# Waits carried by the instructions of four engines in a four-stage transformer kernel

**Trace summary.** One profiled execution on the slowest core, in us unless ns is written; L12 is line 12 of the kernel. 1 busy time (PEld: TensorE's weight loads), 2 busy tenths in 40 slices (PEclk: granted clock), 3 DMA queues, 4 the chain that ended last, 5 costly groups with the idle time before them and its releaser, 6 DMA issues.

```text
span 132.5 us, 3638 instructions; the slowest of 8 cores (131.0 to 132.5 us)
## 1 busy us (share of the span) xinstructions
PE 118.0 (89%) x1007; PEld 86.3 (65%) x1014; DVE 107.4 (81%) x267; ACT 80.6 (61%) x164; POOL 31.4 (24%) x59
## 2 busy tenths in 40 slices
PE   4997999779699999999999995899599988899990
PEld 1342454245249568999984884757397877899990
DVE  4569999999979999986993997099489899965742
ACT  1400579985869543735587448732979858676720
POOL 4804350000500002201301004005200483244530
PEclk9999999999999999999999999999999999999999
DMA  2996989845000000004003106100420000000022
GB/s 67 204 305 230 230 191 264 208 151 157 9 0 0 5 0 2 5 0 77 7 0 48 33 0 58 28 0 0 45 35 0 0 5 2 2 5 0 0 79 79
DMA packets 5298, 8.39 MB, mean 63 GB/s; under 512 B 544, under 2 KB 3616, under 8 KB 5280
## 3 DMA queue, kind: packets, MB, share of 16 engines
q1 hardware_dynamic: 3648, 6.59, 17.4%
q0 software_dynamic: 1632, 1.57, 9.1%
HBM read 9.21 MB, written 0.52 MB: 73 GB/s over the span
## 4 chain that ended last, share of the span: by engine, by line
PE 42%; issue 18%; DVE 18%; ACT 8%; DMA 5%; POOL 4%; DVEq 2%; SPq 1%; ACTq 0%; POOLq 0%; another core or an unknown queue 0%
PE bank L1201 31%; PE bank L1237 7%; DMA xr<-L_attn_x 5%; DVE mask L826 5%; POOL ln_rs L372 2%; PE bank L1219 2%; DVE th_lo L932 1%; DVE g_tx L851 1%; PE bank L1364 1%; ACT q_s L514 1%; DVE ln_st L797 1%; POOL ln_nr L377 1%; DVE xr L790 1%; DVE q_a L887 1%; PE bank L1255 1%
## 5 line engine op out<-in xcount | busy, mean ns | idle before, releaser
L1237 PE MATMUL bank<-mask,table 128*32 128x512 bf16 (+1 forms) x432 | 25.2, 369 | 2.7 <-DVE mask L826 1.5
L826 DVE TENSOR_SCALAR mask<-idx,entry 128x2048 bf16<-128x2048 int16 (+1 forms) x36 | 24.5, 715 | 2.6 <-DMA idx<-gu_idx 2.5
L372 POOL TENSOR_TENSOR ln_rs<-ln_ve,minus_half 128x2 f32<-128x2 f32 x8 | 8.2, 1024 | 51.1 <-DVE ln_ve L805 51.1
L1237 PEld LDWEIGHTS bank<-mask,table 128*32 128x32 bf16 x432 | 10.2, 96 | 15.2 <-issue 8.3
L1201 PE MATMUL bank<-n_hi,tw 128*128 128x256 f32 x64 | 16.4, 293 | 2.7 <-DVE n_lo L817 1.7
L1201 PE MATMUL bank<-n_lo,tw 128*128 128x256 f32 x64 | 15.8, 282 | 0.0
L1201 PEld LDWEIGHTS bank<-n_hi,tw 128*128 128x128 f32 x64 | 12.2, 190 | 4.6 <-issue 4.6
L1201 PE MATMUL bank<-n_hi,fw_hi 128*128 128x256 f32 x44 | 13.3, 303 | 0.2 <-issue 0.2
L383 POOL TENSOR_TENSOR t_acc<-t_acc,t_sq 128x256 f32<-128x256 f32 x12 | 9.2, 770 | 17.1 <-ACT t_sq L559 16.6
L1201 PE MATMUL bank<-n_hi,fw_lo 128*128 128x256 f32 x44 | 12.4, 282 | 0.0
L1201 PE MATMUL bank<-n_lo,fw_hi 128*128 128x256 f32 x44 | 12.4, 282 | 0.0
(11 more groups left out here) (132 smaller groups left out, 287.8 us busy)
## 6 DMA issues: line engine op xcount, KB each, us to landing
idx<-gu_idx SPq DMA_DIRECT2D x4, 512.0 KB, 7.8
idx<-dn_idx SPq DMA_DIRECT2D x3, 512.0 KB, 4.6
q_b<-w_gu POOLq DMA_DIRECT2D x4, 256.0 KB, 5.8
idx<-gr_idx SPq DMA_DIRECT2D x2, 384.0 KB, 6.5
xr<-L_attn_x SPq DMA_DIRECT2D x2, 256.0 KB, 7.7
q_b<-w_pr POOLq DMA_DIRECT2D x2, 256.0 KB, 4.5
out<-xr SPq DMA_DIRECT2D x4, 128.0 KB, 1.8
qkw<-L_attn_Wq SPq DMA_DIRECT2D x1, 256.0 KB, 4.2
```

Of the source, the lines that this page charges most:

```text
L372: g.tensor_tensor(rs[k][:, tiles(b)], ve[k][:, tiles(b)], minus_half[:], ALU.pow).then_inc(ln_rs[k], 1)
L826: v.tensor_scalar(mask[n % MR][:, :, 0:w], idx[l % IR][:, 0:4 * w].rearrange("p (j w) -> p j w", w=w), entry[:, e:e + 1], None, ALU.is_equ ...
L1237: last = mm(lookup_bank(l)[j * QUAD:(j + 1) * QUAD, :], table[:, e, k, :], mask[n % MR][:, j, 0:w], start=(e, k) == (0, 0), stop=(e, k) == ...
```

**Timings so far.**

| | before |
|---|---|
| measured time | 133.56 us |
| profiled execution, span of the slowest core | 132.5 us |
| spans of the 8 cores | 131.0 to 132.5 us |
| TensorE busy | 118.0 us (89%), 1007 matmuls |
| VectorE busy | 107.4 us (81%), 267 instructions |
| ScalarE busy | 80.6 us (61%), 164 |
| GpSimd busy | 31.4 us (24%), 59 |
| mean granted TensorE clock | 1.000 on that core |

**Reference program.**

```python
x = x + recurrence(layernorm(x))      # two block-diagonal sigmoid gates, h = a*h + gated x
x = x + ffn_lut(layernorm(x))         # w = lut[idx]; down(silu(gate(x)) * up(x)), inner size 688
x = x + attention(layernorm(x))       # scores over channels (256 x 256), softmax, Wv, Wo
x = x + ffn_ternary(layernorm(x))     # ternary groups of 64; silu(gate)*up, rms_norm, proj, inner 1024
```

**Modification.** Of the waits ahead of an operation, the last is attached to the operation itself with `_wait_ge`; on TensorE it goes on the first matmul or transpose of a group. Waits whose condition is already implied by an earlier wait of the same engine, or by what the remaining wait implies, are left out. Further waits stay separate instructions. Order, operands and number of the operations are unchanged; the queue that issues most loads (SyncE) is not touched. The core of the diff:

```diff
             def ln_pow(k, b):
-                pool.wait_ge(con, 1)
-                pool.wait_ge(ln_ve[k], b + 1)
-                g.tensor_tensor(rs[k][:, tiles(b)], ve[k][:, tiles(b)], minus_half[:], ALU.pow).then_inc(ln_rs[k], 1)
+                if (k, b) == (1, 0):
+                    pool.wait_ge(con, 1)
+                g.tensor_tensor(rs[k][:, tiles(b)], ve[k][:, tiles(b)], minus_half[:], ALU.pow)._wait_ge(ln_ve[k], b + 1).then_inc(ln_rs[k], 1)
             def ln_shift(k, b):
                 t = b * ST + 1
-                pool.wait_ge(ln_rs[k], b + 1)
-                g.tensor_scalar(nr[k][:, t:t + 1], mv[k][:, t, 0:1], rs[k][:, t:t + 1], -1.0, ALU.mult, ALU.mult).then_inc(ln_nr[k], 1)
+                g.tensor_scalar(nr[k][:, t:t + 1], mv[k][:, t, 0:1], rs[k][:, t:t + 1], -1.0, ALU.mult, ALU.mult)._wait_ge(ln_rs[k], b + 1).then_inc(ln_nr[k], 1)
...
             def ln_copy(k, b):
-                act.wait_ge(ln_t[k], ST * (b + 1))
                 if k == 2:
                     act.wait_ge(g_gx, b + 1)
-                if k == 3:
-                    act.wait_ge(f_z[b], NF)
-                if k == 4:
-                    act.wait_ge(qk_z, ST * (b + 1))
-                    act.wait_ge(v_z, b + 1)
                 dst = n_f if k % 2 else n_hi
-                s.activation(dst[:, :, seq(b)], halves(bank[LN_BANK[k][b]]), ACT.Copy).then_inc(ln_n[k], 1)
+                s.activation(dst[:, :, seq(b)], halves(bank[LN_BANK[k][b]]), ACT.Copy)._wait_ge(ln_t[k], ST * (b + 1)).then_inc(ln_n[k], 1)
...
             def t_silu(m, b):
-                act.wait_ge(t_z[b], m + 1)
                 if m >= TR:
+                    act.wait_ge(t_s2[b], m - TR + 1)
                     act.wait_ge(t_lo[b], m - TR + 1)
-                    act.wait_ge(t_s2[b], m - TR + 1)
-                s.activation(t_sh[b][m % TR][:], bank[T_BANK[b][m % 2]][:, 0:SEQ], ACT.Silu).then_inc(t_s[b], 1)
+                s.activation(t_sh[b][m % TR][:], bank[T_BANK[b][m % 2]][:, 0:SEQ], ACT.Silu)._wait_ge(t_z[b], m + 1).then_inc(t_s[b], 1)
...
             def ln_norm_even(k, b):
                 t = b * ST
-                dve.wait_ge(ln_rs[k], b + 1)
                 if k > 1:
                     dve.wait_ge(ln_t[k - 1], ST * (b + 1))
                 v.tensor_scalar(xn[:, t, :], xr[:, t, :], mv[k][:, t, 0:1], rs[k][:, t:t + 1],
-                                ALU.subtract, ALU.mult).then_inc(ln_xe[k], 1)
+                                ALU.subtract, ALU.mult)._wait_ge(ln_rs[k], b + 1).then_inc(ln_xe[k], 1)
...
             def masks(l, e):
-                dve.wait_ge(ent_in, 1)
-                dve.wait_ge(idx_in[l], 16)
                 w = lookup_width(l)
                 n = GROUPS * l + e
+                if n == 0:
+                    dve.wait_ge(ent_in, 1)
+                if e == 0:
+                    dve.wait_ge(idx_in[l], 16)
+                ins = v.tensor_scalar(mask[n % MR][:, :, 0:w], idx[l % IR][:, 0:4 * w].rearrange("p (j w) -> p j w", w=w),
+                                      entry[:, e:e + 1], None, ALU.is_equal)
                 if n >= MR:
-                    dve.wait_ge(mk_used, n - MR + 1)
-                v.tensor_scalar(mask[n % MR][:, :, 0:w], idx[l % IR][:, 0:4 * w].rearrange("p (j w) -> p j w", w=w),
-                                entry[:, e:e + 1], None, ALU.is_equal).then_inc(mk_ok, 1)
+                    ins._wait_ge(mk_used, n - MR + 1)
+                ins.then_inc(mk_ok, 1)
...
             def ternary_cut(q):
                 i = q % 2
-                dve.wait_ge(q_scale, q + 1)
                 if q >= 2:
                     dve.wait_ge(q_out, q - 1)
-                v.tensor_tensor(q_c[i][:], q_s[i][:], q_a[i][:], ALU.is_lt).then_inc(q_cut, 1)
+                v.tensor_tensor(q_c[i][:], q_s[i][:], q_a[i][:], ALU.is_lt)._wait_ge(q_scale, q + 1).then_inc(q_cut, 1)
...
             def recurrence(f, b):
-                dve.wait_ge(g_dec, KT * b + f + 1)
-                dve.wait_ge(g_nx, b + 1)
-                v.tensor_tensor_scan(g_tx[b][:, f, :], g_a[b][:, f, :], g_x[b][:, f, :], 0.0, ALU.mult, ALU.add).then_inc(g_h, 1)
+                if f == 0:
+                    dve.wait_ge(g_nx, b + 1)
+                v.tensor_tensor_scan(g_tx[b][:, f, :], g_a[b][:, f, :], g_x[b][:, f, :], 0.0, ALU.mult,
+                                     ALU.add)._wait_ge(g_dec, KT * b + f + 1).then_inc(g_h, 1)
...
             def t_low(m, b):
-                dve.wait_ge(t_hi[b], m + 1)
-                v.tensor_tensor(th_lo[:, m, seq(b)], t_sh[b][m % TR][:], f32(th_hi[:, m, seq(b)]), ALU.subtract).then_inc(t_lo[b], 1)
+                v.tensor_tensor(th_lo[:, m, seq(b)], t_sh[b][m % TR][:], f32(th_hi[:, m, seq(b)]), ALU.subtract)._wait_ge(t_hi[b], m + 1).then_inc(t_lo[b], 1)
...
-            def products(parts, first, last):
+            def products(parts, first, last, need, value):
                 ins = None
                 for place, terms in parts:
                     for i, (l, r) in enumerate(terms):
-                        ins = mm(place, l, r, start=first and ins is None, stop=last and i == len(terms) - 1, skip_group_check=True)
+                        begins = ins is None
+                        ins = mm(place, l, r, start=first and begins, stop=last and i == len(terms) - 1, skip_group_check=True)
+                        if begins:
+                            ins._wait_ge(need, value)
                 return ins
             def ln_turn(k, t):
                 b = t // ST
-                pe.wait_ge(con, 2)
-                if t % ST == 0:
-                    pe.wait_ge(ln_xe[k], b + 1)
-                else:
-                    pe.wait_ge(ln_xo[k], b + 1)
-                if k == 2:
+                if (k, t) == (1, 0):
+                    pe.wait_ge(con, 2)
+                if k == 2 and t % ST == 0:
                     pe.wait_ge(x_ok[1], b + 1)
-                if k == 3:
+                if k == 3 and t % ST == 0:
                     pe.wait_ge(f_h[b], NF)
-                if k == 4:
+                if k == 4 and t % ST == 0:
                     pe.wait_ge(s_e, KT * (b + 1))
                 for f in range(KT):
                     at = f * SEQ + (t % ST) * P
                     last = nc.tensor.transpose(bank[LN_BANK[k][b]][:, at:at + P], xn[:, t, f * P:(f + 1) * P], ident[:])
+                    if f == 0:
+                        last._wait_ge(ln_xo[k] if t % ST else ln_xe[k], b + 1)
                 last.then_inc(ln_t[k], 1)
...
             def lookup(l, e):
-                pe.wait_ge(tab, 4 + PARTS)
+                if l + e == 0:
+                    pe.wait_ge(tab, 4 + PARTS)
                 w = lookup_width(l)
                 if e == 0 and l >= 2:
                     pe.wait_ge(lk_out, l - 1)
                 n = GROUPS * l + e
-                pe.wait_ge(mk_ok, n + 1)
                 for k in range(PARTS):
                     for j in range(4):
                         last = mm(lookup_bank(l)[j * QUAD:(j + 1) * QUAD, :], table[:, e, k, :], mask[n % MR][:, j, 0:w],
                                   start=(e, k) == (0, 0), stop=(e, k) == (GROUPS - 1, PARTS - 1))
+                        if k + j == 0:
+                            last._wait_ge(mk_ok, n + 1)
                 last.then_inc(mk_used, 1)
...
             def t_up(m, b):
-                pe.wait_ge(q_out, QGU)
+                if (m, b) == (0, 0):
+                    pe.wait_ge(q_out, QGU)
                 if m == 0:
                     pe.wait_ge(v_ok, b + 1)
-                if m >= 2:
-                    pe.wait_ge(t_h[b], m - 1)
+                need, value = (t_h[b], m - 1) if m >= 2 else (ln_lo[4], b + 1)
                 z = halves(bank[T_BANK[b][m % 2]])
-                pe.wait_ge(ln_n[4], b + 1)
-                pe.wait_ge(ln_lo[4], b + 1)
                 products([(z[:, n, :], [(tw[f][:, n * TI + m * P:n * TI + (m + 1) * P], h[:, f, seq(b)]) for f in range(KT) for h in (n_hi, n_lo)])
-                          for n in range(2)], True, True).then_inc(t_z[b], 1)
+                          for n in range(2)], True, True, need, value).then_inc(t_z[b], 1)
             def t_down(m, b):
-                pe.wait_ge(q_out, QGU + m * D // QC + 1)
+                if b == 0 and m % (QC // D) == 0:
+                    pe.wait_ge(q_out, QGU + m * D // QC + 1)
                 if m == 0:
                     pe.wait_ge(x_ok[3], b + 1)
-                pe.wait_ge(t_hi[b], m + 1)
-                pe.wait_ge(t_lo[b], m + 1)
                 z = halves(bank[DOWN_BANK[b]])
                 last = products([(z[:, t, :], [(h[:, m, b * SEQ + t * P:b * SEQ + (t + 1) * P], td[:, m, :]) for h in (th_hi, th_lo)])
-                                 for t in range(ST)], m == 0, m == NT - 1)
+                                 for t in range(ST)], m == 0, m == NT - 1, t_lo[b], m + 1)
                 if m == NT - 1:
                     last.then_inc(t_y[b], 1)
```

(144 more changed lines are left out.)

140 lines of the change are left out of this document (51 added, 89 removed).

**Outcome.** New time over old: 0.961, so faster.

The kernel after the change takes 128.65 us (median of 4 runs, 128.40 to 128.88); the kernel before takes 133.59 us beside it (133.48 to 133.68). The ratio is 0.961, with a 95% interval of 0.9589 to 0.9631: 3.9% faster, 4.94 us.

A forecast was written before the change was run, and what follows sets the result against it. Unbroken TensorE streams and small hand-offs between VectorE, ScalarE and GpSimd set the end. VectorE's waits 4.7 us plus 0.5 for ScalarE and GpSimd, less about 2 unrealized, leaves 3.2 us of 132.5: 130.3 us predicted, range 127.3 to 132.9.

The forecast's parts named there:

- the gaps of 0.07 to 0.11 us: Between successive waits on VectorE, 0.07 us; on GpSimd, from wait record to power operation, 0.11 us; part of issue time.
- The price per wait: Each separate wait on VectorE's chain costs 0.07 us, a record of 0.02 and 0.05 of issue, saved if carried or dropped.
- The terms of the sum: 4.7 us from VectorE's waits, some 0.5 from ScalarE's and GpSimd's, about 2 not realized; 3.2 us gained.
- TensorE's streams: Unbroken stretches of 54 matmuls in 6.94 us and 40 in 5.03 us; these stay as they are, whatever waits cost.
- VectorE's term: VectorE's chain waits cost 7 us; about two thirds are carried or dropped, which is 4.7 us.
- the second: Waits of ScalarE and GpSimd on the chain add some 0.5 us of gain.
- The count behind VectorE's term: VectorE's queue, 2% of the chain or 2.7 us, less 0.7 us of closing steps: about 100 records of 0.02 us.
- the 2 us that was set aside: About 2 us is not realized, because TensorE's stream and VectorE's own work then end last where small gaps did.
- The step on repeated waits: A repeated wait left out takes no place in the queue, like a carried one; 0.07 us each on VectorE.
- The rival: Carried waits cost as much as separate ones and ternary-weight cleanup delays TensorE: about 134.2 us; chance of slower 0.07.

**Why the prediction was right, and where it was not.**

**The main cause.** What costs is the step between the arrival of the last semaphore and the start of the operation that needs it. It is shorter when the operation carries that wait, and when no other separate wait stands behind it. With the change's shorter list of waits, but each wait separate, the kernel took 131.79 us, ratio 0.9813 to the kernel before; with the same list and order and the last wait carried it took 128.65, ratio 0.961. Carrying alone is thus worth 2.0 points of the 3.9. With the waits carried and all 326 repeated ones put back, ahead of the carried one, the kernel took 128.97 us, 3.7% less than before. In the traces the hand-off from VectorE to GpSimd fell from 0.31 to 0.24 us, start to start, and did so in seven of the eight passes of the layer norms.

**It is not the number of waits.** With 549 separate waits, nearly all already satisfied, added to the changed kernel it took 129.51 us, ratio 0.9674 to the kernel before against 0.961 without them: 0.6% back, about 0.9 us at the medians, with intervals that overlap slightly. With as many separate waits but nothing carried, the ratio was 0.9813. The hand-off between VectorE and GpSimd was 0.24 us with the added waits as without. The Trainium skill, Perfetto Trace Analysis, "DVE / Act Engine Instruction (TENSOR_ADD, Activation, etc)", describes how this can be: an operation is pushed into a hardware wait queue and the sequencer then goes on to the next instruction, while by its section "Sequencer-only Instruction (DRAIN, etc)" a sequencer instruction holds the sequencer for as long as it waits. The runs agree, if a separate wait is taken for such an instruction: beside carried waits, satisfied ones cost next to nothing (0.11 us between the first and last power operation of the layer norms in the traces). That the sequencer does run ahead is inferred from this; no record shows the wait queue.

**Direction and size: right.** 130.3 us was forecast in a range of 127.3 to 132.9, and 128.65 was measured. The forecast looked at the right place, the gaps of 0.07 to 0.11 us beside the records of separate waits.

**The price per wait was wrong.** The forecast took each separate wait on the chain at 0.07 us and let it go wherever the wait was carried or left out. At that price those of the 549 added waits that lie on the chain should have taken much of the gain back, and all of them took 0.6%. A price of this size holds for a wait that comes last (0.31 to 0.24 us from VectorE to GpSimd) and for one that stands behind it (0.05 and 0.11 us in two hand-offs). It is not the price of one that has long been satisfied: in the list of the power operation such a wait stands ahead of the one for the variance, and leaving it out with all waits separate left the hand-off at 0.31 us.

**The terms of the sum were mis-sized, and their errors cancelled.** The forecast had 4.7 us for VectorE's waits, 0.5 us for ScalarE's and GpSimd's, and nothing for TensorE's; of these 5.2 us it gave 2 back, because TensorE's streams and VectorE's own work would end last instead. Changed alone, beside a kernel before of 134.17 us, VectorE's waits gave 2.1 us (132.06), ScalarE's and GpSimd's 1.9 (132.28), TensorE's 1.8 (132.37). That is 5.8 us together, against 5.2 if the 3.9% of the whole change is taken of 134.17: some 0.6 us overlaps by the medians, not 2. So VectorE's term was over twice too large, the second nearly four times too small, and TensorE's was left out although TensorE receives results too. That 4.94 us came, close to the 5.2 before the deduction, is in part luck. The count behind VectorE's term was high as well: the forecast made about 100 records out of a rounded 2%, while the chain of the kernel before has 71 of VectorE's queue, and 31 of ScalarE's and GpSimd's.

**TensorE's streams stayed as they were,** as the forecast had it: 54 matmuls went from 6.94 to 6.84 us. TensorE's share of the chain rose from 42% to 73%, but its streams did not hold back the gain by the 2 us that was set aside for this.

**The step on repeated waits was half right.** The forecast held that a wait that is left out saves its place in the queue as a carried one does. With waits separate, leaving out 326 gave 1.9% (131.79 us). With the others carried it gave 0.2% more (128.97 to 128.65 us beside their own runs of before; ratios 0.9629 and 0.961, not apart by their intervals). The difference fits with where the repeated wait stands. Behind the wait that came last, leaving it out took 0.11 of the 0.85 us from ScalarE to TensorE and 0.05 of the 0.96 us from GpSimd to ScalarE; ahead of it, nothing from VectorE to GpSimd. That this position makes up the whole 1.9% is not shown: no kernel kept all waits separate and only moved the repeated ones ahead.

**The rival fell.** A cost of the carried wait equal to that of the separate one, with a shift of the interleaving against TensorE, would have given 134.2 us. Of the kernels with carried waits the slowest, with TensorE's alone changed, had a median of 132.37 us, beside 134.17 for the kernel before. On the same list of waits, carrying took the time from 131.79 to 128.65 us.

**What to carry to other kernels.**

Let an operation carry the wait that comes last, on every engine that receives results, TensorE's first matmul of a group included; the gain per hand-off is small (0.07 us here from VectorE to GpSimd, about 0.1 from ScalarE to TensorE) and adds up over chains of short operations. Put waits that have long been satisfied ahead of the one that really waits, and don't spend effort on removing them once the real one is carried. Don't read what there is to gain from the share of issue time on the chain of waits: it was 18% before and 18% again in the kernel with 549 satisfied waits added, which is over 4 us faster. Look at single hand-offs instead, start to start, in both kernels. A TensorE that is busy for 89% of the span doesn't rule the gain out.

**What was not expected of the hardware.**

Satisfied separate waits are nearly free when the real waits are carried: 549 of them cost 0.6% by the medians, while 326 repeated ones among separate waits, some of them behind the wait that came last, cost 1.9%.

A tiny GpSimd operation changed its start and its length with its surroundings. The shift of one column in stage two began 1.45 us after the start of the power operation in the kernel before and took 0.95 us; in the kernel after it began after 1.10 us and took 0.26. With TensorE's or VectorE's waits alone changed it took 0.93 and 0.92 us, with those of ScalarE and GpSimd changed 0.27. It isn't the carrying: with the repeated waits left out and nothing carried it began after 1.12 us and took 0.26 as well. From variance to scale that is 2.86 us before, 2.36 with the repeated waits left out and 2.30 after, more than the hand-offs on the way explain. The other seven shifts differ less or not at all, and lengths on GpSimd are rough in the profile. Which neighbour holds it up was not isolated.
